# Delta rule: the chunk inverse as M times inverse with one product and one transposition per level, and the recurrence written out without copies

**Profiler page.** One profiled execution on the slowest core, in us unless ns is written; L12 is line 12 of the kernel. 1 busy time (PEld: TensorE's weight loads), 2 busy tenths in 40 slices (PEclk: granted clock), 3 DMA queues, 4 the chain that ended last, 5 costly groups with the idle time before them and its releaser, 6 DMA issues. The chain is left out here.

```text
span 2281.9 us, 44153 instructions
## 1 busy us (share of the span) xinstructions
PE 1954.2 (86%) x15798; PEld 1230.3 (54%) x15798; DVE 1477.7 (65%) x3295; ACT 1016.6 (45%) x1401; POOL 515.7 (23%) x474
## 2 busy tenths in 40 slices
PE   5489989869669999999997877999768797769998
PEld 3244344355324444444445555767548797657776
DVE  4267777754367888888824457877646472557777
ACT  2188888842404665555664342333340201333333
POOL 0100000002300000000000204677561303216666
PEclk9799999989858999999998978999879999969999
DMA  4400000000233233332200010000000004100000
GB/s 105 95 15 21 19 16 21 8 3 0 70 50 46 48 46 53 53 48 46 40 3 1 5 36 1 1 1 1 11 1 1 1 0 139 46 1 10 10 10 10
DMA packets 68773, 62.25 MB, mean 27 GB/s; under 512 B 12908, under 2 KB 51836, under 8 KB 68612
## 3 DMA queue, kind: packets, MB, share of 16 engines
q1 hardware_dynamic: 66848, 60.61, 12.8%
q10 hardware_dynamic: 1812, 0.18, 0.1%
HBM read 37.56 MB, written 12.71 MB: 22 GB/s over the span
## 5 line engine op out<-in xcount | busy, mean ns | idle before, releaser
L1862 POOL TENSOR_TENSOR X<-X,moe_part 128x512 f32<-128x512 f32 x256 | 325.0, 1270 | 208.0 <-DVE moe_part L1817 206.4
L1301 ACT ACTIVATE attn2s_Pr<-attn2s_scores 128x1024 f32<-128x1024 f32 x288 | 282.4, 1022 | 178.5 <-PE attn2s_scores L1189 121.0
L1730 PEld LDWEIGHTS moe_y<-experts_w2T,moe_glu 128*128 128x128 f32 x2048 | 268.0, 192 | 121.5 <-issue 119.0
L1343 DVE TENSOR_REDUCE attn2s_top<-attn2s_rows 128x1 f32<-128x512 f32 (+3 forms) x640 | 298.3, 525 | 54.4 <-PE attn2s_rows L1208 52.9
L733 ACT ACTIVATE attn0s_Pr<-attn0s_scores 128x1024 f32<-128x1024 f32 x288 | 279.3, 1022 | 64.8 <-PE attn0s_scores L667 64.8
L1721 PE MATMUL moe_h<-XnT,experts_w1T 128*128 128x512 f32 x512 | 266.5, 603 | 22.7 <-PEq L54 22.7
L1787 ACT ACTIVATE moe_glu<-moe_limited 128x512 f32<-128x512 f32 x256 | 160.7, 629 | 265.7 <-DVE moe_limited L1808 265.7
L1730 PE MATMUL moe_y<-experts_w2T,moe_glu 128*128 128x128 f32 x2048 | 269.3, 275 | 0.5 <-ACT moe_glu L1787 0.5
L1808 DVE TENSOR_SCALAR moe_limited<-moe_h,experts_b 128x512 f32<-128x512 f32 x256 | 192.1, 750 | 70.5 <-PE moe_h L1721 69.5
L667 PE MATMUL attn0s_scores<-attn0s_Q,attn0s_K 32*128 32x128 f32 (+3 forms) x2304 | 168.8, 408 | 58.0 <-ACT attn0s_Pr L733 23.5
L1817 DVE TENSOR_TENSOR moe_part<-moe_y,routes 128x512 f32<-128x512 f32 x256 | 176.9, 691 | 34.2 <-PE moe_y L1730 1.7
(11 more groups left out here) (367 smaller groups left out, 2901.7 us busy)
## 6 DMA issues: line engine op xcount, KB each, us to landing
attn2s_Qm<-attn_qc SPq DMA_DIRECT2D x144, 64.0 KB
attn2s_Q<-attn_qc SPq DMA_DIRECT2D x144, 64.0 KB
attn0s_K<-attn_k SPq DMA_DIRECT2D x64, 48.0 KB
attn0s_Q<-attn_q SPq DMA_DIRECT2D x64, 48.0 KB
attn_qc<-attn2p_parts SPq DMA_DIRECT2D x8, 384.0 KB
attn2s_Km<-attn_kc SPq DMA_DIRECT2D x144, 16.0 KB
attn2s_K<-attn_kc SPq DMA_DIRECT2D x144, 16.0 KB
X<-in_L_attn_a_x_dram SPq DMA_DIRECT2D x8, 256.0 KB, 5.3
```

The lines of the kernel that those rows point to most:

```text
L1301: act.activation(Pr[:, (NB * u + i) % NPR, 2 * h:2 * h + 2, :], scores[:, h, :, :], ACT.Exp, scale=scale).then_inc(s_exp, 1)
L1343: ins = dve.reduce_max(top[:, j, qb, kb // 4 + 1:kb // 4 + 2], rows[:, c % NR, at:end], AX_X)
L1730: mm = pe.matmul(y[:, n % RING, i, :], glu[:, n % RING, i * P:(i + 1) * P], EX.w2T[:, e, :], start=True, stop=True)
L1862: pool.tensor_tensor(xt, xt, part[:, n % RING, :, :], ALU.add).then_inc(s_sum, 1)
```

**Old kernel.**

| | before |
|---|---|
| time, median of 3 (us) | 2284.79 (2284.23 to 2286.53) |
| profiled execution: time / span (us) | 2283.66 / 2281.9 |
| granted TensorE clock, mean | 0.929 |
| TensorE busy | 1954.2 us, 86% of the span |
| VectorE busy | 1477.7 us, 65% |
| ScalarE busy | 1016.6 us, 45% |
| GpSimd busy | 515.7 us, 23% |

**Computes.**

```python
def _L1_attn_b_ref(x, Wq, bq, Wk, bk, Wv, bv, Wa, ba, Wb, bb, Wg, bg, Wo, bo):
    ...
    def step(S, inp):
        q_t, k_t, v_t, a_t, b_t = inp
        a = a_t[:, :, None]
        b = b_t[:, :, None]
        Sk = jnp.einsum('bij,bj->bi', S, k_t)
        S = a * (S - b * (Sk[:, :, None] * k_t[:, None, :])) + b * (v_t[:, :, None] * k_t[:, None, :])
        o = jnp.einsum('bi,bij->bj', q_t, S)
        return (S, o)
    ...
    S0 = jnp.zeros((Bb, Cc, Cc), x.dtype)
    _, o = jax.lax.scan(step, S0, xs)
    o = o.swapaxes(0, 1) * gate
    return o @ Wo.T + bo
```

**Change tried.** In `delta_invert`, M is kept out of the loop of levels: `gt` holds M (transposed layout) times the inverse so far. A level transposes `gt` into a bank, masks it with the level's table (now with -1 entries) into `step`, and adds `step`'s product with `gt` to what bank A holds, by a matmul that doesn't clear it; ScalarE copies bank A back to `gt`. Level 0 takes the same form, with the identity added to `step`. A table `below` is new; the identity is subtracted once at the end. The copies of the keys go, the decay table `lad` is made by VectorE, and both rounds are written out. In `delta_scan`, the eight chunks are written out, operands are read in place, the transpose of `U` is made by transposing it, and the query and answer products of a chunk are put among the products of the next one.

```diff
 def delta_invert(nc, name, C, Kt, cols, TT, WT, LT):
...
         @block.tensor
         def _(pe):
-            with pe.Fori(0, NCH // LANES) as r:
+            for r in range(ROUNDS):
...
-                for n in range(1, LEVELS):
-                    for v in range(LANES):
...
-                        for b in range(B):
-                            mm = pe.matmul(A[v][:, b, :], mt[v][:, b, :], x[v][:, b, :], start=True, stop=True)
-                        mm.then_inc(s_pe[v], 1)
-                    for v in range(LANES):
-                        pe.wait_ge(s_dve[v], d + 2 + 2 * n)
-                        for b in range(B):
-                            if n < LEVELS - 1:
-                                pe.matmul(Bk[v][:, b, :], xt[v][:, b, :], prod[v][:, b, :], start=True, stop=True)
-                            mm = pe.matmul(A[v][:, b, :], prod[v][:, b, :], xt[v][:, b, :], start=True, stop=True)
+                for n in range(LEVELS):
+                    for v in range(LANES):
+                        if n == 0:
+                            pe.wait_ge(s_dve[v], d + 2)
+                        else:
+                            pe.wait_ge(s_act[v], a + 3 + n)
+                        for b in range(B):
+                            mm = pe.transpose(Bk[v][:, b, :], gt[v][:, b, :], C["ident"][:, :])
+                        mm.then_inc(s_pe[v], 1)
+                    for v in range(LANES):
+                        pe.wait_ge(s_dve[v], d + 4 + n)
+                        for b in range(B):
+                            mm = pe.matmul(A[v][:, b, :], step[v][:, b, :], gt[v][:, b, :], start=(n == 0 and b == 0), stop=True,
+                                           skip_group_check=True)
                         mm.then_inc(s_pe[v], 1)
...
         @block.scalar
...
+                for n in range(LEVELS - 1):
+                    for v in range(LANES):
+                        act.wait_ge(s_pe[v], p + 6 + 2 * n)
+                        act.copy(gt[v][:, :, :], A[v][:, :, :]).then_inc(s_act[v], 1)
...
         @block.vector
...
                 for v in range(LANES):
                     dve.wait_ge(s_act[v], a + 3)
...
+                    dve.tensor_tensor(gt[v][:, :, :], A[v][:, :, :], at(LT, r, v), ALU.mult).then_inc(s_dve[v], 1)
                     dve.wait_ge(s_dve[v], d + 1)
+                    dve.tensor_tensor(gt[v][:, :, :], gt[v][:, :, :], mask("below"), ALU.mult).then_inc(s_dve[v], 1)
+                for n in range(LEVELS):
                     for v in range(LANES):
                         dve.wait_ge(s_pe[v], p + 5 + 2 * n)
+                        dve.tensor_tensor(step[v][:, :, :], Bk[v][:, :, :], mask(f"level{n}"), ALU.mult).then_inc(s_dve[v], 1)
+                        if n == 0:
+                            dve.wait_ge(s_dve[v], d + 3)
+                            dve.tensor_tensor(step[v][:, :, :], step[v][:, :, :], mask("ident"), ALU.add).then_inc(s_dve[v], 1)
+                for v in range(LANES):
+                    dve.wait_ge(s_pe[v], p + 4 + 2 * LEVELS)
+                    dve.tensor_tensor(flat(TT, r, v), mask("ident"), A[v][:, :, :], ALU.subtract).then_inc(s_dve[v], 1)
...
 def delta_scan(nc, name, C, Kt, Vt, Gt, qT, cols, TT, WT, LT):
...
-        @block.sync
-        def _(sp):
-            with sp.Fori(0, NCH // 2) as r:
...
-                    for dst, src in ((tt, TT), (wt, WT), (qs, qT), (kn, Kt), (bv, Vt)):
-                        sp.dma_start(dst[:, u, :, :], chunk(src, c)).then_inc(s_load[u], 16)
...
         @block.tensor
...
-                    for b in range(B):
-                        pe.matmul(p_ut[:, b, :], bv[:, u, b, :], tt[:, u, b, :], start=True, stop=False)
-                        mm = pe.matmul(p_ut[:, b, :], ST[:, b, :], wt[:, u, b, :], start=False, stop=True)
...
+            for c in range(NCH):
+                pe.wait_ge(s_st, c + 1)
+                if c:
+                    pe.wait_ge(s_u, c)
+                for b in range(B):
+                    pe.matmul(p_u[:, b, :], flat(TT, c)[:, b, :], at(Vt, c)[:, b, :], start=True, stop=False)
+                    mm = pe.matmul(p_u[:, b, :], at(WT, c)[:, b, :], ST[:, b, :], start=False, stop=True)
+                mm.then_inc(s_pu, 1)
...
+                if c:
+                    query(c - 1)
+                pe.wait_ge(s_u, c + 1)
+                pe.wait_ge(s_kd, c + 1)
+                for b in range(B):
+                    mm = pe.matmul(p_st[:, b, :], kd[:, c % 2, b, :], U[:, b, :], start=True, stop=True)
+                mm.then_inc(s_pst, 1)
...
+                for b in range(B):
+                    mm = pe.transpose(p_ut[:, b, :], U[:, b, :], C["ident"][:, :])
+                mm.then_inc(s_put, 1)
+                if c:
+                    answer(c - 1)
+            query(NCH - 1)
+            answer(NCH - 1)
...
 def constants():
...
+        "below": (keys < queries).astype(np.float32),
+        **{f"level{n}": np.where((keys >> (n + 1) == queries >> (n + 1)) & (keys >> n & 1 == 1) & (queries >> n & 1 == 0),
+                                 -1, 0).astype(np.float32) for n in range(LEVELS)},
```

More of the change, by code:

```diff
@@ L2082, in lanes @@
             return [st.sb(f"{n}{v}", [P, B, P]) for v in range(LANES)]
[L2084 to L2087, removed]
+        kb, kT, kbT, lad, gt, step = map(lanes, ("kb", "kT", "kbT", "lad", "gt", "step"))
+        bgk = kT
         A = [st.ps(f"bankA{v}", [P, B, P]) for v in range(LANES)]
         Bk = [st.ps(f"bankB{v}", [P, B, P]) for v in range(LANES)]
-        s_in = [st.sem(f"in{v}") for v in range(LANES)]
+        s_kb = [st.sem(f"kb{v}") for v in range(LANES)]
+        s_lad = [st.sem(f"lad{v}") for v in range(LANES)]
+        s_bgk = [st.sem(f"bgk{v}") for v in range(LANES)]
         s_pe = [st.sem(f"pe{v}") for v in range(LANES)]
@@ L2094, in delta_invert @@
         s_up = st.sem("up")
[L2096 to L2099, removed]
+        ROUNDS = NCH // LANES
+        N_PE = 4 + 2 * LEVELS + 1
+        N_ACT = 3 + LEVELS - 1 + 1
+        N_DVE = 4 + LEVELS - 1 + 1
         block = st.block()
@@ L2103, in mask, with at, flat, each @@
             return C[n][:, :].rearrange("p (o n) -> p o n", o=1).to_broadcast([P, B, P])
+        def at(t, r, v):
+            return t[:, :, :].rearrange("p (b c) n -> p b c n", b=B)[:, :, r * LANES + v, :]
+        def flat(t, r, v):
+            return t[:, :].rearrange("p (b c n) -> p b c n", b=B, n=P)[:, :, r * LANES + v, :]
+        def each(t, r, v):
+            c = r * LANES + v
+            return t.rearrange("p (b c) -> p b c", b=B)[:, :, c:c + 1].to_broadcast([P, B, P])
         @block.gpsimd
@@ L2106, in _, with scale_keys @@
         def _(pool):
+            def scale_keys(r, v):
+                if r:
+                    pool.wait_ge(s_bgk[v], r)
+                    pool.wait_ge(s_pe[v], (r - 1) * N_PE + 2)
+                pool.tensor_tensor(kb[v][:, :, :], at(Kt, r, v), each(cols["beta"], r, v), ALU.mult).then_inc(s_kb[v], 1)
             for v in range(LANES):
-                pool.sem_inc(s_in[v], N_IN)
-            with pool.Fori(0, NCH // LANES) as r:
+                scale_keys(0, v)
+            for r in range(ROUNDS):
@@ L2110, in _ @@
                 for v in range(LANES):
[L2111 to L2116, removed]
@@ L2117, in _ @@
-                for v in range(LANES):
[L2118 to L2123, removed]
+                    pool.wait_ge(s_kb[v], r + 1)
@@ new lines, in _ @@
+                    pool.wait_ge(s_pe[v], r * N_PE + 3)
+                    pool.tensor_tensor(bgk[v][:, :, :], kb[v][:, :, :], each(cols["upto"], r, v),
+                                       ALU.mult).then_inc(s_bgk[v], 1)
+                for v in range(LANES):
+                    pool.wait_ge(s_dve[v], r * N_DVE + 1)
+                    pool.tensor_tensor(at(LT, r, v), at(LT, r, v), mask("upto"), ALU.mult).then_inc(s_up, 1)
+                if r + 1 < ROUNDS:
+                    for v in range(LANES):
+                        scale_keys(r + 1, v)
@@ L2125, in _ @@
         @block.tensor
         def _(pe):
-            for v in range(LANES):
-                pe.sem_inc(s_pe[v], N_PE)
-            with pe.Fori(0, NCH // LANES) as r:
-                a, d = (r + 1) * N_ACT, (r + 1) * N_DVE
+            for r in range(ROUNDS):
+                p, a, d = r * N_PE, r * N_ACT, r * N_DVE
                 for v in range(LANES):
-                    pe.wait_ge(s_in[v], r * N_IN + (N_IN + 3))
-                    pe.wait_ge(s_act[v], a)
-                    pe.wait_ge(s_dve[v], d)
+                    if r:
+                        pe.wait_ge(s_dve[v], d)
@@ L2135, in _ @@
                     for b in range(B):
-                        mm = pe.transpose(A[v][:, b, :], kn[v][:, b, :], C["ident"][:, :])
+                        mm = pe.transpose(A[v][:, b, :], at(Kt, r, v)[:, b, :], C["ident"][:, :])
                     mm.then_inc(s_pe[v], 1)
+                for v in range(LANES):
+                    pe.wait_ge(s_kb[v], r + 1)
```

(199 more changed lines are left out.)

39 lines of the change are left out of this document (2 added, 37 removed).

**After the run.** Faster: a run takes 4.5% less time than it did.

The kernel after takes 2182.51 us (median of 4, 2181.23 to 2183.67) against 2284.51 us for the kernel before in the same comparison: a ratio of 0.9554, 95% interval 0.9537 to 0.957. That is 102 us less; a gain of 88 was predicted.

The account below looks back on a forecast made before the run. The prediction took TensorE to bound both the inversion and the recurrence. From 2284.8 us it took off 67 for the inversion and 21 for the recurrence, giving 2197 us, range 2180 to 2221.

Parts of the forecast that it names:

- Both stages are bound by TensorE: Inversion and recurrence: TensorE sets the time, busy for 165 of 191 us and 69 of 86 us.
- A level falls from 11 to 5.7 us, with VectorE's masks and ScalarE's copies hidden: Inversion: three products become a transposition and a product; four masks and four copies, each under 0.7 us, leave TensorE the limit.
- Level 0 costs 4 us on top of its work: Inversion, each round: level 0 waits for two VectorE operations per lane ahead of it and two in it; 4 us added.
- The inversion saves 67 us: Inversion, both rounds: shorter levels and shorter waits, less level 0's charge, save 31 to 36 us per round; 67 taken.
- The waits that were to shrink to about half: Inversion: 7.1 us idle ahead of the levels and the wait for GpSimd's copies shrink to about half.
- The recurrence saves 21 us: Recurrence: chunks fall from 9.2 to about 6.9 us, saving 18; first loads' wait of about 7 goes; 3 added; 21 taken.
- The drained end: Recurrence: 3 us are added for the drained last chunk.
- Strongest way to the other side: gaps that hold TensorE at half clock: Both stages: gaps double TensorE's 107 and 54 us to 215 and 107, time about 2330 us; chance of slower 0.03.

**Why the prediction was right in direction and cause, and its gain 14 us too small.**

The main cause of the gain is less TensorE work per level of the inversion. A level went from three products for four lanes (10.72 us) to one transposition and one product (5.32 us), with TensorE busy throughout and its granted clock at 1.00 in both kernels. With the new levels alone, and the old recurrence and preparation, the kernel took 2224.82 us against 2282.32: 57.5 us less, of the 102 in all. With each level's transposition done twice, a level grew by exactly that work, from 5.32 to 7.07 us, so TensorE's time is the level's time. One more 0.59 us copy on ScalarE per level left the level at 5.32 us.

Point by point:

- *Both stages are bound by TensorE.* Right for levels 1 to 6, as the two runs above show, and for the recurrence by its trace: 55.7 of its 59.9 us are TensorE's. It did not hold ahead of the levels: TensorE sat idle for 25.9 us of the old inversion, mostly waiting for GpSimd and VectorE, and for 8.4 us of the new one, where level 0 still waits for VectorE.
- *A level falls from 11 to 5.7 us, with VectorE's masks and ScalarE's copies hidden.* Right: 5.32 us. A transposition of four lanes took 1.75 us where 2.0 was assumed. The 0.49 us for one lane was read right behind a wait, where a row of four lasted 0.66 us; without a wait it lasts 0.60.
- *Level 0 costs 4 us on top of its work.* Measured 10.3 and 10.1 us instead of 5.3, so up to 5.0 on top. It waits for VectorE: two operations ahead of the transposition and two behind it for each lane.
- *The inversion saves 67 us.* It saved 73.9, and the terms as they were written do not add up to 67. From 62 to 40 us for the levels less 4 for level 0 is 18 us a round. The waits that were to shrink to about half are 7.1 us ahead of the levels and, for GpSimd's operations, 6.4 us in the first round and 4.7 in the second; half of them adds about 6. That makes about 49 us for both rounds, and a forecast of about 2215 us. The stated 31 to 36 us a round hold more than the whole of these waits, for no reason given, so that the sum came as near as it did is in part luck. What was measured: levels 1 to 6 gave 29.1 and 28.8 us, where 28 were reckoned. The products that make M started 6.8 and 6.4 us earlier, because keys are read in place and the second round's scaled keys are ready, and gave 1.7 us more because they ran at full clock from their start (7.14 us in each round instead of 8.33 and 7.69). Level 0 came free: it took the place of the 7.1 us of idle time ahead of the old levels and of a transposition of the old inverse behind it (16 instructions, 3.4 to 3.5 us at about half clock). From the products that make M to level 1 it was 10.7 and 10.6 us before, 10.3 and 10.1 after; the terms had charged level 0, had no old transposition in them and counted only half of the idle time as gained. In the kernel with the new levels and the old recurrence, putting the old preparation back cost 14.8 us; its parts were not tried one by one.
- *The recurrence saves 21 us.* It saved 26.6 us in the trace, 27.5 by the medians when the old recurrence was put back; the terms give 22, of which 21 was taken. Seven chunks went from 9.21 to 6.69 us where 6.9 was reckoned, which gives 17.6 us. The first chunk gave 5.0 us, about twice as much as another: it went from 11.67 to 6.63 us. Two things are in this. The first chunk now holds no query and answer of a chunk before it, 1.8 us of work; the forecast charged it at the drained end, where the last chunk's query and answer now run with nothing beside them, but took it off nowhere. And the lower clock cost it 2.5 us before, behind 8.9 us of idle time, and 1.6 after, for with the same work at full clock it took 5.05 us in the run with doubled transpositions. TensorE now starts 0.5 us after the stage begins instead of 7.2 us. The drained end costs 2.7 us, 3 were reckoned. How much each part of the recurrence is worth was read from the two traces; no run tried them one by one.
- *Strongest way to the other side: gaps that hold TensorE at half clock.* It did not come about. The granted clock rose from 0.91 to 0.98 over the inversion and from 0.94 to 0.97 over the recurrence, while TensorE's idle time fell from 25.9 to 8.4 us and from 17.2 to 4.2 us. The lower clock did appear in level 0, the one level with gaps, in some of the traces. With the added copy it held from level 0's second product to its end and cost 1.6 us; in the run with the new levels alone level 0 had a granted clock of 0.83 in the second round and still took 10.1 us.

So the mechanism was right, and the forecast gain was too small mainly in three places: the stretch of level 0, the preparation and the first chunk of the recurrence. Time at the lower clock behind a wait is a part of this, about 6 us: 3.4 in the two transpositions of the old inverse, 1.7 in the products that make M and 0.9 in the first chunk. The rest is work that goes and that the terms did not hold, and waits that went further than to half.

**What to carry to other kernels.**

Where one engine is busy without a break at full clock, count its instructions: the time of the stage follows them, even if a rewrite adds steps on other engines, as long as enough independent lanes hide these. A reordering can be worth more than the wait that the trace shows, for the work just behind a wait can run at the lower clock too: 16 transpositions took 3.47 us behind the wait ahead of the old levels, and 1.75 us inside the new ones. It need not: behind the same wait of 2.19 us the first chunk of the new recurrence took 6.63 us in one execution and 5.05 in another. So look at the duration of the same instruction right after the wait and later. When work moves from one place to another, charge it where it arrives and take it off where it leaves. And the busy share of the whole program need not move when the engine that bounds its stages gets less work (86% before and after), so compare spans between the same two events.

**What the runs showed of the hardware.**

The clock rose in a stretch of transpositions alone. In the kernel before, TensorE waited for 7.1 us and then did nothing but 16 transpositions; windows over these and over the products behind them:

```profile
1723.60:1727.07 3.47, 3.47 (x17) 3.47 (x17) 1.75 (x3) 1.76 (x3) 0.00 (x0) 0.50 0.00 0
1727.07:1731.00 3.93, 3.93 (x35) 3.93 (x34) 2.08 (x3) 0.58 (x1) 0.00 (x0) 0.94 0.00 0
```

The granted clock was at the lower level (0.50, 1.2 GHz) throughout the transpositions and near full behind them. The inversion of the kernel after starts, 1.3 us behind a few small products, with 32 transpositions and nothing else; windows over the first 16 and over the second:

```profile
1693.74:1697.18 3.44, 3.44 (x16) 3.44 (x17) 3.44 (x3) 1.76 (x3) 3.44 (x3) 0.50 0.01 2
1697.18:1699.71 2.53, 2.53 (x18) 2.53 (x17) 2.51 (x2) 1.85 (x4) 1.96 (x2) 0.69 0.00 0
```

The clock was at the lower level in the first and rose within the second. In the kernel that does each level's transposition twice, half of all instructions in levels 1 to 6 are transpositions, and their stretch of 42.4 us ran at 1.00. The Trainium skill, page "TensorE: Matmul & The Clock Gate", section "Part 4: PE-mode transpose", holds that full clock does not engage for transpositions; these rows differ, and the measurement decides.

An f32 transposition of 128x128 took 0.109 us from start to start at full clock (16 in 1.75 us), half of an f32 product of the same size, which is two instructions (32 in 3.57 us for 16 products).

In these rows VectorE slowed down while GpSimd was at work, but only where both of its operands lay in SBUF. Timeline of level 0 in the second round of the kernel after; L2129 is GpSimd's masking of the decay tables, L2221 reads a PSUM bank and L2224 reads SBUF twice:

```profile
1763.67 6.76 POOL L2129 TENSOR_TENSOR delta_LT<-delta_LT,c_upto 128x512 f32<-128x512 f32 x4
...
1767.54 0.68 DVE L2221 TENSOR_TENSOR delta6i_step<-delta6i_bankB,c_level 128x512 f32<-128x512 f32 x1
...
1768.26 1.04 DVE L2224 TENSOR_TENSOR delta6i_step<-delta6i_step,c_ident 128x512 f32<-128x512 f32 x1
...
1771.62 0.69 DVE L2224 TENSOR_TENSOR delta6i_step<-delta6i_step,c_ident 128x512 f32<-128x512 f32 x1
```

The same addition takes 1.04 us while GpSimd is busy and 0.69 us at 1771.62, when it is done; the one that reads PSUM stays at 0.68 us. The Trainium skill, page "SBUF — State Buffer", section "Who interferes with whom", says that a VectorE instruction with two SBUF inputs contends with a GpSimd one that reads SBUF; the trace agrees, with these durations.
